# The second image's near blocks are loaded once, and its last two bands are issued on two queues

**Profiler page.** One profiled execution on the slowest core, in us unless ns is written; L12 is line 12 of the kernel. 1 busy time (PEld: TensorE's weight loads), 2 busy tenths in 40 slices (PEclk: granted clock), 3 DMA queues, 4 the chain that ended last, 5 costly groups with the idle time before them and its releaser, 6 DMA issues.

```text
span 661.4 us, 9598 instructions; the slowest of 8 cores (650.4 to 661.4 us)
## 1 busy us (share of the span) xinstructions
PE 508.5 (77%) x4002; PEld 272.0 (41%) x4002; DVE 376.9 (57%) x587; ACT 254.2 (38%) x367; POOL 94.8 (14%) x63
## 2 busy tenths in 40 slices
PE   0799989995799598989399954646988777678165
PEld 0376434332244254734155421222654455246155
DVE  3201327999941522137778899998577763962000
ACT  0522441000345435323954949532618615223000
POOL 5000204535410000020000030130020010003000
PEclk9989999998999899878887976778889888789678
DMA  8999600000000003000027224828577695888881
GB/s 263 364 343 351 213 0 1 0 0 1 0 1 1 0 17 112 16 17 1 0 45 270 51 61 98 298 65 238 158 180 205 158 228 156 259 195 190 212 248 36
DMA packets 89133, 83.54 MB, mean 126 GB/s; under 512 B 59520, under 2 KB 70784, under 8 KB 88320
## 3 DMA queue, kind: packets, MB, share of 16 engines
q1 hardware_dynamic: 88704, 82.35, 42.9%
q0 software_dynamic: 384, 0.56, 0.4%
HBM read 37.80 MB, written 45.09 MB: 125 GB/s over the span
## 4 chain that ended last, share of the span: by engine, by line
PE 43%; DVE 17%; SPq 13%; ACT 9%; issue 9%; DMA 8%; POOL 1%; POOLq 0%; DVEq 0%; ACTq 0%
PE ps L645 9%; SPq L541 8%; PE ps L854 7%; PE ps L791 4%; PE ps L881 4%; PE ps L714 4%; DMA near_samp<-img_dram 4%; PE ps L770 4%; SPq L545 3%; DVE work L1077 2%; PE ps L670 2%; DVE work L1085 2%; PE ps L895 2%; DMA early_weights<-weights_in 2%; PE ps L808 1%
## 5 line engine op out<-in xcount | busy, mean ns | idle before, releaser
L714 PE MATMUL ps<-work,early_weights 128*128 128x512 f32 x144 | 66.9, 612 | 11.0 <-DVE work L1077 6.5
L854 PE MATMUL ps<-partial,cst 64*64 64x384 f32 (+1 forms) x252 | 57.7, 598 | 21.9 <-DVE big L1388 14.3
L854 PE MATMUL ps<-hats_spread,cst 64*64 64x384 f32 (+1 forms) x504 | 64.3, 586 | 11.4 <-DVE hats_spread L1388 7.4
L881 PE MATMUL ps<-band,near_samp 128*16 128x96 f32 (+1 forms) x1344 | 33.7, 266 | 30.5 <-DMA near_samp<-img_dram 24.9
L714 PEld LDWEIGHTS ps<-work,early_weights 128*128 128x128 f32 x144 | 26.6, 193 | 50.1 <-issue 25.2
L881 PEld LDWEIGHTS ps<-band,near_samp 128*16 128x16 f32 x1344 | 30.2, 114 | 37.0 <-issue 36.9
L854 PEld LDWEIGHTS ps<-hats_spread,cst 64*64 64x64 f32 x504 | 22.9, 151 | 46.1 <-issue 25.7
L854 PEld LDWEIGHTS ps<-partial,cst 64*64 64x64 f32 x252 | 19.9, 156 | 53.5 <-issue 24.6
L1727 ACT ACTIVATE near_samp<-ps 128x512 f32<-128x512 f32 x16 | 9.6, 611 | 76.8 <-PE ps L881 65.9
L1388 DVE TENSOR_TENSOR hats_spread<-hats_spread 128x1344 f32<-128x1344 f32 x21 | 32.2, 1552 | 9.4 <-PE ps L854 9.3
L895 PE MATMUL ps<-near_samp,wout 128*128 128x256 f32 x128 | 33.0, 403 | 2.8 <-ACT near_samp L1727 2.8
(11 more groups left out here) (331 smaller groups left out, 965.4 us busy)
## 6 DMA issues: line engine op xcount, KB each, us to landing
band<-taps_dram SPq DMA_DIRECT2D x56, 288.0 KB
taps_dram<-hats_spread SPq DMA_DIRECT2D x10, 1280.0 KB, 18.3
taps_dram<-partial SPq DMA_DIRECT2D x52, 192.0 KB
near_samp<-img_dram SPq DMA_DIRECT2D x42, 128.0 KB
taps_dram<-om SPq DMA_DIRECT2D x20, 192.0 KB
img_dram<-hats_spread SPq DMA_DIRECT2D x2, 1344.0 KB, 25.1
band<-taps_dram SPq DMA_DIRECT2D x28, 96.0 KB
hats_spread<-taps_dram SPq DMA_DIRECT2D x8, 288.0 KB
```

Source lines behind the costliest of these rows:

```text
L714: pe.matmul(m.bank(4 + i % 4), w2x[:, half, tap, :], m.tr[:, h * HALF:(h + 1) * HALF], start=True, stop=True).then_inc(s_w[f], 1)
L854: mm = pe.matmul(ps[turned(x, a), 4 + a, to], ident[rows_in, rows_in], planes[rows_in, j, source], start=(k == 0 and j == 1), stop=(step = ...
L881: mm = pe.matmul(o, nears[place][:, pair, turn, g * CG:(g + 1) * CG], bands[place][:, pair, :, place_at:place_at + z - a, g, :], start=(c ...
```

**Starting point.**

| what | value |
|---|---|
| time, median of 3 runs | 662.11 us (661.61 to 663.55) |
| the profiled execution | 663.24 us |
| span of its slowest core | 661.4 us |
| TensorE matmul busy | 508.5 us, 77% of the span |
| VectorE / ScalarE / GpSimd busy | 376.9 / 254.2 / 94.8 us |
| chain that ended last, whole span | PE 43%, DVE 17%, SPq 13%, ACT 9%, issue 9%, DMA 8% |
| chain from 470 us on | SPq L541 24.4%, PE L881 13.5%, PE L854 11.6%, DMA near_samp<-img_dram 10.6%, SPq L545 8.3% |
| stretch 330 to 420 us | PE busy 72.29 of 90 us, DVE 80.44, DMA share 0.43 |
| stretch 560 to 590 us | PE busy 20.82 of 30 us, DVE 23.69, DMA share 0.84 |
| stretch 640 to 662 us | PE busy 10.85 of 22 us, DMA share 0.25 |

**Task.**

```python
x = x + L0(gn(x)); x = x + L1(gn(x)); x = x + L2(gn(x)); x = x + L3(gn(x))

def L3(x, ...):
    inp = jnp.transpose(x, (0, 2, 3, 1))
    xproj = inp @ in_w + in_b
    x1 = gelu(layer_norm(depthwise3x3(x) + dw_b))
    offset = x1 @ off_w + off_b                                  # 16 groups x 9 taps x 2
    mask = softmax((x1 @ mask_w + mask_b).reshape(N, H, W, G, 9), -1)
    out = _dcnv3_core(xproj, offset, mask)
    return jnp.transpose(out @ out_w + out_b, (0, 3, 1, 2))

# _dcnv3_core: every pixel and group sums 9 taps, each read bilinearly from the
# projected image at (grid + offset), times the mask
samp = (v00 * (1 - wx) + v01 * wx) * (1 - wy) + (v10 * (1 - wx) + v11 * wx) * wy
return jnp.einsum('hwpc,hwp->hwc', samp, m)
```

**Patch.** Four things. The second image's near blocks (16 of them, one for each place in the image) are loaded once, by a stream `near` of SyncE, into SBUF that held weights, after the side work of that image has read them. The second image's loads of a quarter are then the 12 band loads alone. For quarters 2 and 3 of the second image SyncE issues the six band loads of `b == 0`, and ScalarE's queue the six of `b == 1` (stream `loads`). The step lists of all engines are new; of them the lists of SyncE are shown, and the ends of those of TensorE and ScalarE.

```diff
+STREAMS = {"first": "F", "near": "N", "loads": "L", "side": "S", "hats": "H", "far": "P", "rows": "W", "sample": "X"}
 ORDER = {
     "sync":
-        "W s S5 s2 S2 s S s2 W S s W2 s W2 s W X W X W X W X w2 X w2 X w2 X3 x2 w2 x w2 x5",
+        "N S2 s S2 X S s3 W s S4 W s W s2 W3 n s n W n W X W X W w2 X w2 X w n w X3 x2 w2 x w2 x5",
     "tensor":
...
-        "X w X2 w2 X w3 X w X w3 X w X3 w2 p w3 p x2 w5 x10",
+        "s X2 w2 X w3 X2 w X w3 X2 w X w4 p w x2 w3 p w2 x10",
...
     "scalar":
...
-        "w x6",
+        "H W4 H W s W H W s W h W2 h2 W2 h W2 w h X2 w h X h w X w3 X2 h w4 X2 h w h w5 x2 w2 x l x l x4",
...
+        freed = [wdw[:, :, :, :, :].rearrange("p s k t n -> p (s k t n)")[:, i * C:(i + 1) * C] for i in range(9)]
+        freed += [wts[:, k, WTS[name][0] - NEARLY:WTS[name][0] - NEARLY + C] for k in range(K) for name in ("pw", "in_w", "om_w")]
+        freed += [rows[:, 0:C]]
...
+        def load_blocks(eng, n, quarter, b):
+
+            place, _ = band_of(n, quarter)
+            side, down = quarter // 2, quarter % 2
+            for pair in range(PAIRS):
+                for j, a, z, at in BLOCKS[side]:
+                    source = taps_dram[n % 2, side]
+                    first = BW + ((down * PAIRS + pair) * QB + b) * XP + j * BW - side * XP
+                    cells = bass.AP(source.tensor, source.offset + first * DIAGONAL + a * RUN,
+                                    [[ROW, REACHED], [CELL, BW], [1, (z - a) * RUN]])
+                    to = bands[place][b * YI * BW:b * YI * BW + SPAN, pair, b, at:at + z - a, :, :]
+                    eng.dma_start(to.rearrange("p s g i -> p (s g i)"), cells).then_inc(s_bl[place], 16)
+
+        def two_queues(n, quarter):
+
+            return n == batches - 1 and quarter >= 2
...
             def load_band(n, quarter):
...
+                room_for_band(sp, n, quarter)
+                for b in range(QB):
+                    if b == 0 or not two_queues(n, quarter):
+                        load_blocks(sp, n, quarter, b)
+                if n < batches - 1:
+                    for pair in range(PAIRS):
+                        for turn, (j, _, _, _) in enumerate(BLOCKS[quarter // 2]):
+                            load_near(n, quarter % 2 * PAIRS + pair, j, near_of(n, quarter, pair, turn), s_bl[0])
+
+            def near(n):
+                yield
+                if n == batches - 1:
+                    sp.wait_ge(s_oms[n], TILES)
+                    sp.wait_ge(s_imgw[n], 16 * TILES)
+                    for top in range(YB // QB):
+                        if top:
+                            yield
+                        for j in range(JB):
+                            load_near(n, top, j, freed[top * JB + j], s_near)
...
+            def loads(n):
+                yield
+                if n == batches - 1:
+                    for quarter in range(4):
+                        if two_queues(n, quarter):
+                            if quarter > 2:
+                                yield
+                            room_for_band(ac, n, quarter)
+                            rows_needed(ac, n, quarter)
+                            load_blocks(ac, n, quarter, 1)
```

More of the change, by code:

```diff
@@ L112 @@
 PLACES = _at
-STREAMS = {"first": "F", "side": "S", "hats": "H", "far": "P", "rows": "W", "sample": "X"}
+STREAMS = {"first": "F", "near": "N", "loads": "L", "side": "S", "hats": "H", "far": "P", "rows": "W", "sample": "X"}
 ORDER = {
     "sync":
-        "W s S5 s2 S2 s S s2 W S s W2 s W2 s W X W X W X W w2 X w2 X w2 X3 x2 w2 x w2 x5",
+        "N S2 s S2 X S s3 W s S4 W s W s2 W3 n s n W n W X W X W w2 X w2 X w n w X3 x2 w2 x w2 x5",
     "tensor":
[3 rows of a table removed]
[3 rows of a table added]
     "vector":
[6 rows of a table removed]
[6 rows of a table added]
     "scalar":
-        "f F2 f S3 s S2 s3 S s S s2 S2 s S s S2 s S s3 S2 s S s S5 s S s S2 s2 S s S s2 S s3 S s S3 s S5 H2 s H s S "
-        "s2 H W s2 W s2 H W2 H2 W2 s H W2 H2 W2 h W h W s W2 h W3 h W X2 w h w X2 w2 h w2 X h2 w X w3 X2 h2 w6 x w x "
-        "w x6",
+        "F2 f2 s2 S4 s2 S s S2 s2 S2 s2 S4 s4 S3 s S2 s S8 s3 S3 s S4 s3 S s S L s4 S H3 s2 S s2 H2 s2 W2 H s2 W H W "
+        "H W4 H W s W H W s W h W2 h2 W2 h W2 w h X2 w h X h w X w3 X2 h w4 X2 h w h w5 x2 w2 x l x l x4",
     "gpsimd":
-        "S F f S2 s2 S s S3 s S s2 S4 s3 S s3 S W s S2 s2 P2 X w p2 x",
+        "F S f S2 s2 S7 s S2 s3 S s6 S2 s W S s P s P X w p2 x",
 }
@@ L225, in build @@
         bands = [band[:, :, :, :, :, :], hats_spread[:, 0:WIDE].rearrange("p (a b s g i) -> p a b s g i", a=PAIRS, b=QB, s=PLACES, g=G)]
-        nears = [o.rearrange("p (a j c) -> p a j c", a=PAIRS, j=SEEN) for o in (near_samp[:, 0:NEAR], hats_spread[:, WIDE:WIDE + NEAR])]
         def band_of(n, quarter):
@@ L425, in build @@
         s_w2 = [[sem(f"s_tap_weight_rows_in_dram_{i}_{a}") for a in range(2)] for i in range(SETS)]
+        s_near = sem("s_last_image_near_loaded")
         s_bl = [sem(f"s_band_and_image_loaded_{i}") for i in range(2)]
@@ L439, in build @@
         FILLS = -(-B * PIXELS * C // P // (2 * 3 * E * HG)) - (-GAPS // GAPS_AT_ONCE)
-        PHASE_LOADS = 16 * PAIRS * SEEN * (QB + 1)
+        BAND_LOADS = 16 * PAIRS * SEEN * QB
+        PHASE_LOADS = BAND_LOADS + 16 * PAIRS * SEEN
         STORES = 16 * 2
@@ L488, in run, with near_of, room_for_band, rows_needed @@
                     next(of[taken[0]], None)
+        freed = [wdw[:, :, :, :, :].rearrange("p s k t n -> p (s k t n)")[:, i * C:(i + 1) * C] for i in range(9)]
+        freed += [wts[:, k, WTS[name][0] - NEARLY:WTS[name][0] - NEARLY + C] for k in range(K) for name in ("pw", "in_w", "om_w")]
+        freed += [rows[:, 0:C]]
+        def near_of(n, quarter, pair, turn):
+            side, down = quarter // 2, quarter % 2
+            if n < batches - 1:
+                return near_samp[:, (pair * SEEN + turn) * C:(pair * SEEN + turn + 1) * C]
+            return freed[(down * PAIRS + pair) * JB + BLOCKS[side][turn][0]]
+        def load_blocks(eng, n, quarter, b):
+            place, _ = band_of(n, quarter)
+            side, down = quarter // 2, quarter % 2
+            for pair in range(PAIRS):
[8 more added lines that the diff above has]
+            return n == batches - 1 and quarter >= 2
+        def room_for_band(eng, n, quarter):
+            place, before = band_of(n, quarter)
+            if before == 0:
+                eng.wait_ge(s_blank, 4 if place else 2)
+            else:
+                eng.wait_ge(s_s, 2 * before)
+        def rows_needed(eng, n, quarter):
+            needed = n * TWOS + ((quarter // 2 + 1) * D + 1) // 2
+            for i in range(SETS):
+                for a in range(2):
+                    wait(eng, s_w2[i][a], 32 * uses(i, needed))
         @block.sync
@@ L522, in _, with load_near @@
             assert fills == FILLS
+            def load_near(n, top, j, to, signal):
+                sp.dma_start(to, img_dram[n, top * QB * YI:top * QB * YI + P // BW, R + j * BW:R + (j + 1) * BW, :]).then_inc(signal, 16)
             def load_band(n, quarter):
[L526 to L545, removed]
+                room_for_band(sp, n, quarter)
@@ L600, in sample @@
                     if quarter % 2 == 0:
[L601 to L604, removed]
+                        rows_needed(sp, n, quarter)
                     load_band(n, quarter)
@@ L611, in sample @@
                     yield
-            run("sync", side=side, rows=rows_of_weights, sample=sample)
+            run("sync", side=side, near=near, rows=rows_of_weights, sample=sample)
             sp.wait_ge(s_stored, batches * STORES)
@@ L866, in sample @@
                         if part == 0:
-                            pe.wait_ge(s_bl[place], PHASE_LOADS * (before + 1))
+                            if n < batches - 1:
+                                pe.wait_ge(s_bl[place], PHASE_LOADS * (quarter + 1))
+                            else:
+                                pe.wait_ge(s_bl[place], (BAND_LOADS if place else 4 * n * PHASE_LOADS + BAND_LOADS * (quarter + 1)))
+                                pe.wait_ge(s_near, 16 * JB * YB // QB)
                         if at == 0 and part == 0:
@@ L880, in sample @@
                                             .rearrange("p (b x i) -> p b x i", b=PAIRS * QB, i=YI)[:, pair * QB:(pair + 1) * QB, x:x + z - a, :]
-                                        mm = pe.matmul(o, nears[place][:, pair, turn, g * CG:(g + 1) * CG],
+                                        mm = pe.matmul(o, near_of(n, quarter, pair, turn)[:, g * CG:(g + 1) * CG],
                                                        bands[place][:, pair, :, place_at:place_at + z - a, g, :],
@@ L1728, in sample @@
                                        bank(6 + part).rearrange("p (b x i) -> p b i x", b=2 * PAIRS * QB, i=YI), ACT.Copy).then_inc(s_samp, 1)
-            run("scalar", first=first, side=side, hats=hats, rows=rows_of_weights, sample=sample)
+            def loads(n):
```

(2 more changed lines are left out.)

**Effect.** New time over old: 0.9647, so faster.

The changed kernel takes 638.79 us (median of 4 runs, 633.89 to 641.06), the kernel before beside it 661.86 us. The ratio is 0.9647, with a 95% interval of 0.9612 to 0.9681: 23 us faster. Medians quoted here can hold a disturbed execution; the ratios leave those out, so the two need not agree to the last digit.

The account below looks back on a forecast made before the run. The prediction took loading the bands, mainly their bytes, to bound the kernel where the change acts: 662.1 - 10 (last two quarters) - 4 (second image's quarter 0) = 648 us, between 640 and 657, with the new order counted as nothing.

Parts of the forecast that it names:

- the reason given for the loads: Where the change acts, loading the bands bounds the kernel, not arithmetic; the larger gain is bytes, 768 of 3456 KB per quarter.
- the new order of the steps: The replaced step lists of all engines: counted as nothing, with a few microseconds either way.
- about 15 were forecast: Second image's quarter 0: its 2.75 MB need 11 us and a landing, about 15, instead of loading from 558.30 to 579.19.
- the 4 us counted: Second image's quarter 0: 6 us gained, 4 counted, because VectorE must still finish the last weight rows, which come next.
- The 10 us in the last two quarters: Second image's last two quarters: 5.5 MB at 241 GB/s, about 24 us instead of 34, so 10 us off the end.
- 24 were forecast for the landing: Last two quarters' loads: 23 us at 241 GB/s, about 24 with the first landing, instead of 34.
- What was taken as unchanged behind the landing: After the last band lands: what follows the landing stays, so no gain or loss there.
- a second queue alone gains little: Last two quarters: transfers nearly as tight as their issue, so a second queue alone gains only the few microseconds between them.
- The way to the other side: Near loads ahead of first-image row stores wait for late side work, shifting stores and bands some 20 us: 668 us; slower 0.07.

**Why the prediction was wrong on the size and right on the side.**

The forecast was 648 us, between 640 and 657; the kernel took 638.79. Faster was right, and the reason given for the loads held as far as a run tried it. The step that failed was the sentence that the new order of the steps counts as nothing, with a few microseconds either way; the runs put about 12 us in its place.

- **The new order, counted as nothing, is worth about 12 us: by itself it is half of the gain, and the main cause of the time lying below the range.** With the step lists alone replaced the kernel took 647.05 us against 658.84, ratio 0.9821 (0.9788 to 0.9855). Half of it comes from the lists up to the first row of tap weights (653.05 us with these alone), half from the lists behind (653.51 us with these alone). The profile of before had two signs of it. VectorE was over 91% busy from 340 us to the first band load near 441, so what it gets done earlier can move everything behind: with the new order it had done 180.6 us of work by 340 us, in the old order 171.1 us, and 172.1 us with the new loads in the old order. And TensorE stood still for 9.6 us up to 328.9 us and for 7.3 us up to 442.3 us (core 6) in front of steps of the far points, with VectorE as the releaser; the first wait is gone with the new lists up to the weight rows, the second with the new lists behind them, on all eight cores. The prediction's rows began at 470 us, and VectorE's 80.44 busy us of the 90 from 330 us on, which stood in the table, entered no term. The Trainium skill, "Perfetto Trace Analysis", section "Optimization Strategy", says that the most contended engine can change from one regime of a kernel to the next, and advises to look within a regime for the gaps of the engine in question and for what it waits for there; the trace of before agrees that it has such a regime, with VectorE busy 91.79 of the 100 us from 340 us on. That VectorE's lead and these two waits carry the order's gain is argued from the traces; what the runs show is the gain of each half of the lists.

- **The loads (the second image's blocks of the projected image, the near blocks, loaded once; its last two bands of tap weights issued on two queues) were forecast at 14 us, 10 of them in the last two of the second image's four quarters and 4 in its quarter 0, and measured at about 10 in all.** With only the new loads, in the old order, the kernel took 648.84 us against 658.84, ratio 0.9851 (0.9817 to 0.9884). In the traces of before and after the split is 7 and 6: from the first load of the last two quarters to the end 50.2 us became 43.1, and from the second image's first band load to that point 53.0 became 47.0. Of these 6 us, 3 lie in quarter 0 (26.9 us to quarter 1's first load became 23.8) and 3 behind it (26.2 us to quarter 2's first load became 23.3), where the sum had no term. The first product of quarter 0 came 18.0 us after its first load (21.3 before, medians of the cores), where about 15 were forecast; so the 4 us counted lie near the measured 3 by luck, as they were 6 us less an allowance for the weight rows that come next. The medians of the cores in single traces thus give 13 us, the times of the slowest core 10; the runs do not settle where the rest goes.

- **The 10 us in the last two quarters were 7.** From the first load to the first product of the last quarter 33.8 us became 25.6, where 24 were forecast for the landing; after that first product the end comes 17.5 us later instead of 16.4. What was taken as unchanged behind the landing thus grew by 1 us.

- **That a second queue alone gains little because bytes and not issues bound the end was right for the loads as they are now.** With all loads of the changed kernel put back on SyncE's queue it took 636.24 us, ratio 0.9670 (0.9640 to 0.9701) against 0.9647 (0.9612 to 0.9681) with it. So of the loads' gain the near blocks, loaded once, are what the times show; the second queue shows nothing. Two things in the traces fit this: the DMA share is 0.78 to 0.79 either way, and the engine that issues six of the loads needs 5.2 to 5.8 us for them, which stand ahead of its copy of the previous quarter on the chain. Whether bytes or issues bound the end of the kernel before is not shown, since the near blocks took 12 of 36 issues away together with their bytes, and no run separates the two. The Trainium skill, "DMA: Bandwidth & Descriptors", section "Issuing engines are not separate DMA queues", says that transfers started by several engines interleave on the same 16 DMA engines, and that a second issuing engine saves sequencer time alone; the trace agrees, with a share of 0.78 to 0.79 either way.

- **The way to the other side did not occur.** The near loads, set ahead of row stores, were to hold up the stores and all behind them. In the changed kernel the first 12 go out between 400.17 and 426.29 us (core 0) in short groups, and the row stores around them are 5 to 14 us earlier than before in the medians of the cores, not later.

**What to carry to other kernels.**

When a diff also reorders the steps of all engines, the order is a term of the sum like any other; here it was worth about 12 of 23 us. Look in the profile of before for the engine that is busy throughout the longest stretch, for what holds back its start, and for engines that stand still at the head of their own list while the releaser is an engine still far from done.

Before a second issuing queue is added, set the first queue's issue time against that of the transfers, and count the new issues as work of the engine that makes them. Here 24 issues of 0.74 us on one queue, some 18 us, stood against 28.5 us from the first of these loads to the first product of the last quarter; six issues took over 5 us of ScalarE's time on the chain, and the times show no gain.

Parts that were tried one by one multiplied here to the whole within its interval: the order and the loads to 0.9821 x 0.9851 = 0.9675 against 0.9647 measured, and the two halves of the order to 0.9925 x 0.9921 = 0.9847 against 0.9821.

**What the runs showed of the hardware.**

- While only band loads were issued, from 595 to 605 us, the mean DMA share was 0.78 to 0.79 on core 1, whether SyncE alone issued the last loads or ScalarE half of them; with near blocks among the loads it was 0.85 in the kernel before (620 to 640 us). The slowest dimension of a band load is 12 in DRAM and 96 partitions in SBUF, that of a near block 16 and 128. The Trainium skill, "DMA: Bandwidth & Descriptors", section "Why a DMA increments its semaphore by 16 and not by 1", says that such a transfer is spread over the largest number of engines up to 16 that divides the slowest dimension of both sides; an estimate from this page of the Trainium skill is 12 of 16 engines, 0.75, for the band loads. The measured shares lie 0.03 to 0.04 above what 12 engines could reach, and the measurement decides. No run here changed the 12 rows, so why the share stays below 0.85 is not shown.

- A wait of TensorE cost more than its length. After ScalarE's issues had kept it idle from 593.86 to 600.55 us (core 0), the first eight output products took 3.78 us; with all loads on SyncE's queue, where TensorE came to them busy, the same eight took 1.99 us. The granted clock was 0.50 in the slices from 595 to 605 us, the lower of its two levels, 1.2 GHz, and 1.00 where they took 1.99 us. By core the eight took 3.40 to 3.78 us with the two queues, and with one queue 1.99 us on seven cores and 2.90 on the other, where the clock was 0.66. In the kernel before (core 6) the clock stood at 0.50 to 0.51 from 325 to 335 us and at 0.50 from 440 to 445 us, around the ends of the waits of 9.6 and 7.3 us.
